# Values folded into the last of 19 iterations, new batches in pass A, pass B and the scan, and a refresh schedule of 3, 3, 3, 2, 3, 2 tiles

## The diff under test

One cycle of six iterations refreshes 3, 3, 3, 2, 3 and 2 tiles, which together are the 16 tiles, where each of the six refreshed three before. The 19th iteration refreshes one tile, scales the values tile by tile, and TensorE multiplies a tile by its values in the place of the row sums; their sums stand in other banks. The projection of q is released in two halves and waits for nothing of the head before; the stores of the jobs in pass A come two steps earlier; pass B takes its row sums two tiles at a time; and in the scan each pair of products of 512 columns is one instruction of 1024, with the two scans of a state one behind the other.

```diff
-REFRESHED = [range(0, 3), range(3, 6), range(6, 9), range(9, 12), range(12, 15), range(13, 16)]
+REFRESHED = [range(0, 3), range(3, 6), range(6, 9), range(9, 11), range(11, 14), range(14, 16), range(0, 1)]
...
-PERIOD = len(REFRESHED)
+PERIOD = len(REFRESHED) - 1
+LAST = PERIOD
...
-ORDERS = {3: "hhhfhfhhpphpfhph"}
-SUM_AFTER = {3: (8, 10, 10, 11)}
+ORDERS = {2: "hhhhhfhhpphfphph", 3: "hhhfhfhhpphpfhph", 1: "hhhfhhphhphphhhp"}
+SUM_AFTER = {2: (5, 6, 7, 7), 3: (8, 10, 10, 11), 1: (3, 3, 3, 3)}
...
-        JOB_STORED_AFTER = (6, 10, 14, 18)
+        JOB_STORED_AFTER = (4, 8, 12, 16)
...
-        UNITS_PER_HEAD = FAST // PERIOD * UNITS[PERIOD] + UNITS[FAST % PERIOD]
+        UNITS_PER_HEAD = FAST // PERIOD * UNITS[PERIOD] + len(units(LAST))
...
-                pe.wait_ge(out_stored, n + 1)
                 for c in range(NC):
                     last = pe.matmul(banks[:, c, :], wqd[:, :, :].rearrange("p a d -> p (a d)"),
                                      xT[:, c * CH:(c + 1) * CH], start=True, stop=True)
-                last.then_inc(qd_made, 1)
+                    if c % 2:
+                        last.then_inc(qd_made, 1)
+                pe.wait_ge(out_stored, n + 1)
...
@@ -286,9 +287,10 @@
                         last = pe.matmul(banks[:, 2 * (m % 3) + c, :], kk[:, t * P:(t + 1) * P], qq[:, columns],
                                          start=True, stop=True)
                     last.then_inc(b_ready, 1)
-                    if half and t >= 2:
-                        pe.wait_ge(w_ready, wdone + t - 1)
-                        rowsum(t - 2, t == 2, False)
+                    if half and t >= 3 and t % 2:
+                        for j in (t - 3, t - 2):
+                            pe.wait_ge(w_ready, wdone + j + 1)
+                            rowsum(j, j == 0, False)
...
-            def fresh_logits(i, done, lu, j, c):
+            def fresh_logits(i, done, lu, j, c, buffers):
...
+                if lu >= buffers:
+                    pe.wait_ge(unit_done, done + lu - buffers + 1)
+                pe.matmul(banks[:, 4 + lu % buffers, :], kk[:, j * P:(j + 1) * P], qq[:, c * CH:(c + 1) * CH],
...
-            def iteration(i, done, wdone, u, last_iteration):
+            def values(j, first, last_one):
+                for c in range(NC):
+                    last = pe.matmul(banks[HD * (c % 2):HD * (c % 2) + HD, 6 + c // 2, :], vals[:, j, :],
+                                     expo[:, j, c * CH:(c + 1) * CH], start=first, stop=last_one)
+                return last
+
+            def iteration(i, done, wdone, u, n, last_iteration):
...
-                        fresh_logits(i, done, lu, jj, c)
-                    pe.wait_ge(w_ready, wdone + k + 1)
-                    if not last_iteration:
+                        fresh_logits(i, done, lu, jj, c, 2 if last_iteration else 3)
+                    if last_iteration:
+                        pe.wait_ge(v_scaled, NT * n + k + 1)
+                        last = values(j, k == 0, k == NT - 1)
+                    else:
+                        pe.wait_ge(w_ready, wdone + k + 1)
                         last = rowsum(j, k == 0, k == NT - 1)
-                if not last_iteration:
-                    last.then_inc(rowsum_ready, 1)
-
...
+                last.then_inc(out_made if last_iteration else rowsum_ready, 1)
...
-                act.wait_ge(qd_made, n + 1)
-                act.activation(qd[:, :], flat(banks, 0, NC), ACT.Identity, bias=bqd_scaled[:, :],
-                               scale=HD ** -0.5).then_inc(qd_stored, 1)
+                for half in range(2):
+                    columns = slice(2 * CH * half, 2 * CH * (half + 1))
+                    act.wait_ge(qd_made, 2 * n + half + 1)
+                    act.activation(qd[:, columns], flat(banks, 2 * half, 2), ACT.Identity, bias=bqd_scaled[:, :],
+                                   scale=HD ** -0.5).then_inc(qd_stored, 1)
...
+
+                def scale_values(k):
+                    how, j = tiles[k]
+                    dve.wait_ge(w_ready, NT * (i + n + 1) + k + 1)
+                    dve.tensor_scalar(vals[:, j, :], vals[:, j, :], FAST_LIFT, w[:, j:j + 1], ALU.mult,
+                                      ALU.mult).then_inc(v_scaled, 1)
...
+                    if last_iteration and k >= 2:
+                        scale_values(k - 2)
                 inverse(NT - 1)
+                if last_iteration:
+                    scale_values(NT - 2)
+                    scale_values(NT - 1)
...
-                    dve.wait_ge(w_ready, NT * ITERS * (n + 1))
-                    dve.tensor_scalar(wlift[:, :], w[:, :], FAST_LIFT, None, ALU.mult).then_inc(wlast_ready, 1)
-                    dve.wait_ge(wlast_ready, n + 1)
-                    dve.tensor_tensor(vals[:, :, :], vals[:, :, :],
-                                      wlift[:, :].unsqueeze(2).broadcast_to([P, NT, HD]),
-                                      ALU.mult).then_inc(v_scaled, 1)
...
+                    def input_products(n):
+                        dve.wait_ge(S["b_made"], g * NS + n + 1)
+                        wide = ps[:, 2 * (n % 2), :].unsqueeze(1).broadcast_to([P, DI, TG])
+                        dve.tensor_tensor(dbu[:, n % 2, :, :], du[:, :, :], wide, ALU.mult).then_inc(S["b_used"], 1)
+
+                    input_products(0)
...
-                                              ALU.mult).then_inc(S["hc_ready"], 1)
+                            dve.tensor_tensor_scan(hist[:, n, ct, :], da[:, m % 4, :], dbu[:, n % 2, ct, :],
+                                                   state[:, n, ct:ct + 1], ALU.mult, ALU.add).then_inc(S["scanned"], 1)
+                        if n + 1 < NS:
+                            input_products(n + 1)
+                        if n >= 2:
+                            dve.wait_ge(S["y_ready"], g * (NS * DI) + DI * (n - 1))
+                        dve.wait_ge(S["c_made"], g * NS + n + 1)
+                        dve.wait_ge(S["scanned"], g * (NS * DI) + DI * (n + 1))
+                        wide = ps[:, 1 + 2 * (n % 2), :].unsqueeze(1).broadcast_to([P, DI, TG])
+                        dve.tensor_tensor(hc[:, DI * (n % 2):DI * (n % 2) + DI, :], hist[:, n, :, :], wide,
+                                          ALU.mult).then_inc(S["hc_ready"], DI)
```

More of the change, by code:

```diff
@@ L82, in sinkhorn_fast @@
         w = sb("w", [P, NT])
-        wlift = sb("wlift", [P, NT])
         lnrow = sb("lnrow", [P, CH])
@@ L126, in sinkhorn_fast @@
         least_ready = sem("least_ready")
-        wlast_ready = sem("wlast_ready")
         v_scaled = sem("v_scaled")
@@ L249, in pass_a @@
             def pass_a(n):
-                pe.wait_ge(qd_stored, n + 1)
                 for m in range(2 * NT):
                     t, half = m // 2, m % 2
+                    if m < 2:
+                        pe.wait_ge(qd_stored, 2 * n + m + 1)
                     if m < 2:
@@ L301, in rowsum @@
                 return last
-            def fresh_logits(i, done, lu, j, c):
+            def fresh_logits(i, done, lu, j, c, buffers):
                 if lu < NC:
                     pe.wait_ge(row_ready, NC * i + c + 1)
-                if lu >= 3:
-                    pe.wait_ge(unit_done, done + lu - 2)
-                pe.matmul(banks[:, 4 + lu % 3, :], kk[:, j * P:(j + 1) * P], qq[:, c * CH:(c + 1) * CH],
+                if lu >= buffers:
+                    pe.wait_ge(unit_done, done + lu - buffers + 1)
+                pe.matmul(banks[:, 4 + lu % buffers, :], kk[:, j * P:(j + 1) * P], qq[:, c * CH:(c + 1) * CH],
                           start=True, stop=True).then_inc(unit_ready, 1)
-            def iteration(i, done, wdone, u, last_iteration):
+            def values(j, first, last_one):
[4 more added lines that the diff above has]
+            def iteration(i, done, wdone, u, n, last_iteration):
                 pe.wait_ge(urow_ready, i + 1)
@@ L319, in iteration @@
                     for lu, (r, jj, c) in todo[LEAD[k]:LEAD[k + 1]]:
-                        fresh_logits(i, done, lu, jj, c)
-                    pe.wait_ge(w_ready, wdone + k + 1)
-                    if not last_iteration:
-                        last = rowsum(j, k == 0, k == NT - 1)
-                if not last_iteration:
-                    last.then_inc(rowsum_ready, 1)
[L327 to L333, removed]
+                        fresh_logits(i, done, lu, jj, c, 2 if last_iteration else 3)
[4 more added lines that the diff above has]
+                        pe.wait_ge(w_ready, wdone + k + 1)
+                        last = rowsum(j, k == 0, k == NT - 1)
+                last.then_inc(out_made if last_iteration else rowsum_ready, 1)
             pe.wait_ge(const_ready, CONSTS)
@@ L345, in _ @@
                             i = n * FAST + q * PERIOD + u
-                            iteration(i, n * UNITS_PER_HEAD + q * UNITS[PERIOD] + UNITS[u], NT * (i + n + 1), u, False)
```

(38 more changed lines are left out.)

## The computation

```python
q, k, v = (proj(Wq, bq), proj(Wk, bk), proj(Wv, bv))        # 8 heads of 64
logits = jnp.einsum('bhqd,bhkd->bhqk', q, k) / jnp.sqrt(jnp.float32(D))
def body(_, la):
    la = la - logsumexp(la, axis=-1, keepdims=True)
    la = la - logsumexp(la, axis=-2, keepdims=True)
    return la
log_alpha = jax.lax.fori_loop(0, N_ITERS, body, logits)     # 20
out = jnp.einsum('bhqk,bhkd->bhqd', jnp.exp(log_alpha), v)
# in the Mamba part, for each of 16 states:
h = h * dA + (dt_t * u_t)[:, :, None] * B_t[:, None, :]
y_t = jnp.einsum('bdn,bn->bd', h, C_t)
```

## Where the time went without the edit

| what | value |
|---|---|
| time, median of 3 runs (lowest, highest) | 13307.87 us (13298.45, 13318.85) |
| the profiled execution's own time | 13312.41 us |
| its span | 13310.6 us |
| TensorE matmul busy | 11782.1 us, 89% |
| VectorE busy | 9960.1 us, 75% |
| ScalarE busy | 7944.9 us, 60% |
| GpSimd busy | 6065.8 us, 46% |
| mean granted TensorE clock | 0.919 of full speed |

### One profiled run, no edit

The page is one execution under the profiler, slowest core; times in us unless marked ns, Lnnn a source line. Parts: engine busy times, 40 slices in busy tenths (PEclk is TensorE's granted clock), DMA queues, the critical chain, the costliest instruction groups (busy, mean ns, idle before and its releaser), DMA issues. The chain is left out here.

```text
span 13310.6 us, 179850 instructions
## 1 busy us (share of the span) xinstructions
PE 11782.1 (89%) x58882; PEld 3696.6 (28%) x58882; DVE 9960.1 (75%) x16538; ACT 7944.9 (60%) x14595; POOL 6065.8 (46%) x1899
## 2 busy tenths in 40 slices
PE   6666898989999898989899998989898999989897
PEld 2222322222222222222222222222222222222223
DVE  7777686877778686868777786868687777868684
ACT  2223475666667575756666675757566666757573
POOL 3322263644536262636445362626364453626262
PEclk6666899999999999999999999999999999999997
DMA  0000000000000000000000000000000000000001
GB/s 13 5 5 5 6 1 3 1 3 1 3 1 1 3 1 3 1 3 1 5 2 3 1 1 3 1 3 1 3 1 3 1 3 2 1 3 1 3 1 41
DMA packets 44101, 48.39 MB, mean 4 GB/s; under 512 B 14884, under 2 KB 35886, under 8 KB 41774
## 3 DMA queue, kind: packets, MB, share of 16 engines
q1 hardware_dynamic: 43094, 35.39, 0.9%
HBM read 20.70 MB, written 14.68 MB: 3 GB/s over the span
## 5 line engine op out<-in xcount | busy, mean ns | idle before, releaser
L540 DVE SCALAR_TENSOR_TENSOR f_expo<-f_expo,f_banks 128x2048 f32<-128x2048 f32 x2736 | 6193.6, 2272 | 325.1 <-ACT f_ub L408 324.6
L591 POOL TENSOR_TENSOR f_expo<-f_expo,f_ub 128x2048 f32<-128x2048 f32 x1216 | 5530.0, 4588 | 1966.4 <-ACT f_ub L408 1966.4
L299 PE MATMUL f_banks<-f_expo,f_w 128*1 128x512 f32 x38912 | 4430.8, 592 | 36.5 <-DVE f_w L494 36.5
L308 PE MATMUL f_banks<-f_qq,f_kk 128*128 128x512 f32 x7296 | 3729.5, 647 | 16.8 <-DVE f_qq L526 11.8
L413 ACT ACTIVATE f_expo<-f_expo,f_floor 128x2048 f32<-128x2048 f32 x1216 | 2428.1, 1998 | 605.0 <-POOL f_expo L591 604.8
L419 ACT ACTIVATE f_expo<-f_banks,f_expbias 128x512 f32<-128x512 f32 x3648 | 2494.7, 691 | 466.7 <-PE f_banks L308 340.3
L308 PEld LDWEIGHTS f_banks<-f_qq,f_kk 128*128 128x128 f32 x7296 | 1355.6, 200 | 2410.7 <-issue 1225.7
L587 POOL TENSOR_TENSOR f_expbias<-f_expbias,f_lntotal 128x3 f32<-128x3 f32 x304 | 59.7, 196 | 4092.4 <-ACT f_lntotal L400 4092.4
L299 PEld LDWEIGHTS f_banks<-f_expo,f_w 128*1 128x1 f32 x38912 | 859.2, 83 | 3365.6 <-issue 2429.4
L526 DVE TENSOR_TENSOR f_qq<-f_qq,f_lnrow 1x512 f32<-1x512 f32 x1216 | 847.0, 697 | 896.7 <-ACT f_lnrow L403 866.4
L286 PE MATMUL f_banks<-f_qq,f_kk 128*128 128x512 f32 x2048 | 1016.5, 632 | 61.6 <-ACT f_expo L393 34.8
(11 more groups left out here) (207 smaller groups left out, 6202.6 us busy)
## 6 DMA issues: line engine op xcount, KB each, us to landing
head_out<-f_outT SPq DMA_DIRECT2D x32, 256.0 KB, 3.2
o_heads_T<-head_out SPq DMA_DIRECT2D x8, 1024.0 KB, 10.5
m_x_tok<-in_x SPq DMA_DIRECT2D x8, 256.0 KB, 2.6
xn_T<-m_xnT SPq DMA_DIRECT2D x8, 256.0 KB, 2.0
partial<-m_fin SPq DMA_DIRECT2D x8, 256.0 KB, 2.2
f_xT<-xn_T SPq DMA_DIRECT2D x2, 1024.0 KB, 5.1
o_base<-partial SPq DMA_DIRECT2D x8, 256.0 KB, 3.4
out<-o_done SPq DMA_DIRECT2D x8, 256.0 KB, 2.3
```

Of the source, the lines that this page charges most:

```text
L299: last = pe.matmul(banks[32 * c:32 * c + 1, 7, :], w[:, j:j + 1], expo[:, j, c * CH:(c + 1) * CH], start=first, stop=last_one)
L308: pe.matmul(banks[:, 4 + lu % 3, :], kk[:, j * P:(j + 1) * P], qq[:, c * CH:(c + 1) * CH], start=True, stop=True).then_inc(unit_ready, 1)
L540: dve.scalar_tensor_tensor(out=expo[:, j, :], in0=expo[:, j, :], scalar=FAST_FLOOR, in1=flat(banks, 0, NC), op0=ALU.max, op1=ALU.mult, acc ...
L591: pool.tensor_tensor(expo[:, j, :], expo[:, j, :], ub[:, :], ALU.mult).then_inc(product_ready, 1)
```

## Expected

Ordinary iterations were taken as balanced, VectorE and TensorE ending together, and pass B as bound by TensorE. Gains of -376 us and +190 us in the iterations gave about -185 us: 13,120 us, range 12,970 to 13,250.

## Timing with the edit

New time over old: 0.9971, so close to no change.

Over 18 runs of each kernel the changed one takes 13275.99 us (13248.9 to 13303.31) against 13316.48 us, a ratio of 0.9971 with a 95% interval of 0.9964 to 0.9978: some 40 us faster, where about 185 us had been forecast.

The account below looks back on a forecast made before the run.

Parts of the forecast that it names:

- The head's end: Each head's end: values start after about three scaled tiles, VectorE ahead, -256 us; projection skips wait for output's copy, -20 us.
- The scan: In the scan, two products of 680 ns become one of about 1225 ns and waits between dependent instructions go: -35 us.
- Pass B: Pass B stays bound by TensorE and gains at most 1 us per head: -15 us.
- Pass A: In pass A the waits of 1.01 us before a job go, some 3 us per head: -50 us.
- The two-tile iterations: Iterations with two fresh tiles take about 30.1 us, 2 us more, from one more VectorE tile; 96 in all: +190 us.
- The feared clock loss: Gaps on TensorE in two-tile iterations lower its clock: 5 us each instead of 2, 480 us, about 13,410 us in all.

## Looking back

### Why the prediction was right in its iterations and wrong in its sum

The kernel became about 40 us faster instead of 185. In the two profiled executions the head's end and pass A gain 285 us, and the iterations, the first block and pass B take 268 us of it back. The cost of the iterations had been forecast. The main cause of the shortfall is that work moved onto VectorE, or moved in time on it, met GpSimd's instructions: VectorE and GpSimd then waited for each other. With the 16 scalings of the values put into another instruction whose second input lies in PSUM, the changed kernel took 13151.33 us instead of 13275.99; with the scan's products in PSUM alone it took 13201.19 us.

- **The head's end (forecast 17 us per head, measured 10.5).** The forecast said that VectorE has 16 small scalings there "but stays ahead", so that the values run at TensorE's pace. That step failed. While GpSimd multiplied its four tiles, three scalings of 0.23 us took 2.34, 4.42 and 2.29 us, so TensorE's values began some 2 us late and had gaps: they take 34.3 us from the first record to the last, and 30.1 us without that hold. Without it the head's end is 41.1 us against 57.9 before, a gain of 16.8 us: the forecast's number. The half clock of the first tile of values is no part of the loss, as it is there before the change and without the hold as well.
- **The scan (forecast -35 us, measured +50).** The forecast counted two products of 680 ns against one of 1.2 us, which came out (1191 ns), and took the scans as they were. That step failed: two scans one behind the other run into GpSimd's two sums and take 3.42 us, and the sums 4.32 us; with one of the scan's inputs in PSUM it is 2.45 and 2.49 us. From its first scan to its last product a group grew from 83.3 to 87.5 us, 34 us in 8 groups. The other 16 us lie between a group's last product and the next group's first scan, and vary: profiled executions with the same first block took 1480.9 to 1504.7 us for it. The Trainium skill (SBUF — State Buffer, Who interferes with whom) states that "A DVE instruction with two SBUF inputs contends with a GpSimd instruction that reads SBUF"; the trace agrees, in the 3.42 and 2.45 us.
- **Pass B (forecast -15 us, measured +50).** The forecast said that pass B "stays bound by TensorE" and gains up to 1 us per head. That step failed. Two row sums in one go keep the next logits back for 1.9 us, and three pairs of banks don't cover it: TensorE waits 1.09 us for ScalarE in each pair of tiles, 156.5 us in all heads instead of 34.8. With the row sums behind every tile again, the waits are 34.8 us and pass B is 3.9 us per head shorter, of which the iterations behind it took 1.5 us back; the time was 13248.52 us. Why they took it back stays open.
- **Pass A (forecast -50 us, measured -117).** The forecast was that waits of 1.01 us before a job of TensorE go, 3 us per head. Right in its mechanism, too small: the jobs stand 6.7 us apart instead of 7.8 or more, and the first V matmul behind them, which waited in the same way, gains too: 5.3 us per head. The V matmuls' own stretch is another 2.0 us shorter, for which no run shows the cause.
- **The two-tile iterations (forecast +190 us, measured +168 over all iterations).** The forecast was that a fresh tile less relieves TensorE beside the path and gives VectorE a tenth tile on it, 30.1 us instead of 28.1. The mechanism and the length are right: such an iteration takes 30.0 us. The 28.1 us that it was compared with is the shorter of two lengths of an iteration, 28.1 and 29.5 us, by TensorE's clock in its fresh tiles; the mean in those places was 28.6, so the charge is 1.4 us 96 times, 135 us. The other 33 us lie in iterations that the forecast did not count, 20 of them in the first of each head; that the sum came near 190 is luck. With three fresh tiles everywhere the kernel took 13134.28 us. The feared clock loss, 5 us per two-tile iteration, did not come.

Five terms, then: the iterations came near their term, pass A was undersized by 67 us, and the head's end, the first block and pass B fell short by 108, 85 and 65 us. The first and second of those three are VectorE and GpSimd holding each other up, but for some 16 us of the first block. That the kernel became faster at all is in part luck: the 67 us that pass A gave beyond its term are more than the 40 us that are left. What the four reversals give together was not tried.

### What to carry to other kernels

Before work is moved to VectorE, or its order is changed, look up in the timeline what GpSimd does at that moment, and where the operands lie: an instruction of 0.23 us may cost the rest of a GpSimd instruction of 4.5 us. If a stretch needs both engines, try an operand in PSUM (here idle banks, or an input that is read and not used). And where two engines end an iteration together, taking work from one to give it to the other can make it longer, whatever is taken: here a tile of 2.29 us more on VectorE cost 1.4 us on average.

### What the hardware showed that was not expected

Which of the two engines comes first by 0.2 us can decide who waits. In the first iteration behind pass B VectorE first judges the sums, so that GpSimd's first product can begin before VectorE's four subtractions on 512 elements are done. These then take 7.04 us instead of 2.83, of which the last takes 4.9 us:

```profile
8205.34 7.04 DVE L529 TENSOR_TENSOR f_qq<-f_qq,f_lnrow 1x512 f32<-1x512 f32 x4
...
8207.33 9.46 POOL L599 TENSOR_TENSOR f_expo<-f_expo,f_ub 128x2048 f32<-128x2048 f32 x2 [5.32 <-ACT f_ub L411]
```

The six traces show it both ways. In 74 of their 96 heads the product began up to 0.2 us before the last subtraction, which then took 4.9 us or a little more; in the other 22 it began with it or later, and the subtraction took 0.7 us. The kernel before has 4 such heads of 16, the changed one 15, and there the first iteration is 33.2 us long with the hold and 31.4 us in the one head without it. That GpSimd held the subtraction, both of whose inputs lie in SBUF, is read from the traces alone; no run isolates it. In the scan GpSimd paid too: its sum of 512 columns took 2122 ns on average with the scans beside it, and 1264 ns with the scan's products in PSUM.
